# Queries and keys projected separately in pairs of heads, scores over 64 rows on alternating halves of the array

## What was changed

The product matrix `m_qk` is replaced by the transposed weights `wq_t` and `wk_t`, with two heads' 64 channels stacked on the 128 rows. One projection gives the queries of two heads (head 0 on rows 0 to 63, head 1 on rows 64 to 127), a second their keys; both are copied to `qs` by one instruction, as before. The scores of a head contract over its 64 rows, and the four score matmuls of a pair alternate between the upper and the lower half of the rows, and between the two banks of `S`. Scores are now issued for two heads at once, at the end of every even slot, when the exponentials of both heads before have been taken; the row maximum of a head is taken one slot later than before. The copy of the new `hT2` waits for the last projection instead of the last scores.

```diff
@@ -107,7 +89,8 @@
         bdt = sb("bdt", [P, HALF])
         a_neg = sb("a_neg", [P, HALF, NS])
         d_skip = sb("d_skip", [P, HALF])
-        m_qk = sb("m_qk", [P, H, DM])
+        wq_t = sb("wq_t", [P, H // 2, P])
+        wk_t = sb("wk_t", [P, H // 2, P])
         wv_t = sb("wv_t", [P, NE * DH])
         wg_t = sb("wg_t", [P, 2, NE, H])
         wo_t = sb("wo_t", [DH, NE, DM])
@@ -183,8 +166,9 @@
         ob = sb("ob", [P, 2, DM])
 
 
-        wq_stage = V2[0:DH, :, :, :].rearrange("p s r d -> p (s r d)")[:, 0:H * DM].rearrange("p (h c) -> p h c", h=H)
-        wk_stage = V2[0:DH, :, :, :].rearrange("p s r d -> p (s r d)")[:, H * DM:2 * H * DM].rearrange("p (h c) -> p h c", h=H)
+        qk_stage = V2[:, :, :, :].rearrange("p s r d -> p (s r d)")
+        wq_stage = qk_stage[:, 0:H * DH].rearrange("p (a c) -> p a c", c=DM)
+        wk_stage = qk_stage[:, H * DH:2 * H * DH].rearrange("p (a c) -> p a c", c=DM)
         vst = v[:, :, :, :].rearrange("p s r d -> p (s r d)")
         wv_stage = vst[:, 0:512].rearrange("p (a c) -> p a c", a=4)
         ws_stage, wd_stage = vst[:, 512:640], vst[:, 640:768]
@@ -347,7 +331,7 @@
                      (a_neg[:, :, :], A_log.rearrange("(a p) n -> p a n", p=P)),
                      (d_skip[:, :], D.rearrange("(a p) -> p a", p=P)),
                      (c_stage, c_in), (wmod_stage, wmod),
-                     (wq_stage, Wq.rearrange("h d c -> d h c")), (wk_stage, Wk.rearrange("h d c -> d h c")),
+                     (wq_stage, Wq.rearrange("(a e) d c -> (e d) a c", e=2)), (wk_stage, Wk.rearrange("(a e) d c -> (e d) a c", e=2)),
                      (wv_stage, Wv.rearrange("(a e) d c -> (e d) a c", e=2)),
                      (ws_stage, Ws.rearrange("h e c -> (h e) c")), (wd_stage, Wd.rearrange("h e c -> (h e) c")),
                      (wo_stage, Wo.rearrange("e f d -> f e d"))]
@@ -437,9 +421,9 @@
 
             for i in range(4):
                 pe.wait_ge(su_act.sem, su_act.at(0, 5 + i))
+                stage, a0 = (wq_stage, wk_stage)[i // 2], 4 * (i % 2)
                 for j in range(4):
-                    last = nc.tensor.matmul(X[:, j * P:(j + 1) * P], wq_stage[:, 4 * i + j, :], wk_stage[:, 4 * i + j, :],
-                                            start=True, stop=True)
+                    last = nc.tensor.transpose(X[:, j * P:(j + 1) * P], stage[:, a0 + j, :], ident)
                 last.then_inc(su_pe.sem, 1)
 
             pe.wait_ge(su_dve.sem, su_dve.at(0, 1))
@@ -555,23 +539,26 @@
 
             def project_q(k, n):
 
-                s, h = divmod(2 * n, H)
+                s, a = divmod(n, H // 2)
                 if n == 0:
                     pe.wait_ge(s_hT2.sem, s_hT2.at(k, 1))
                 pe.wait_ge(s_qs.sem, s_qs.at(k, n))
-                for j in range(2):
-                    last = nc.tensor.matmul(Q[:, j * L:(j + 1) * L], m_qk[:, h + j, :], hT2[:, s * L:(s + 1) * L],
+                for j, w in enumerate((wq_t, wk_t)):
+                    last = nc.tensor.matmul(Q[:, j * L:(j + 1) * L], w[:, a, :], hT2[:, s * L:(s + 1) * L],
                                             start=True, stop=True)
                 last.then_inc(s_q.sem, 1)
 
-            def scores(k, i):
-                s = i // H
-                pe.wait_ge(s_qs.sem, s_qs.at(k, i // 2 + 1))
-                pe.wait_ge(s_ex.sem, s_ex.at(k, i - 1))
+            def scores(k, n):
+
+                pe.wait_ge(s_qs.sem, s_qs.at(k, n + 1))
+                pe.wait_ge(s_ex.sem, s_ex.at(k, 2 * n))
                 for it in range(2):
-                    last = nc.tensor.matmul(S[i % 2][:, it * L:(it + 1) * L], qs[:, i // 2 % 2, i % 2, it * P:(it + 1) * P],
-                                            hT2[:, s * L:(s + 1) * L], start=True, stop=True)
-                last.then_inc(s_sc.sem, 1)
+                    for e in range(2):
+                        rows = slice(e * DH, (e + 1) * DH)
+                        last = nc.tensor.matmul(S[e][:, it * L:(it + 1) * L], qs[rows, n % 2, 0, it * P:(it + 1) * P],
+                                                qs[rows, n % 2, 1, :], start=True, stop=True)
+                        if it:
+                            last.then_inc(s_sc.sem, 1)
 
             def turn_probs(k, i):
                 pe.wait_ge(s_ex.sem, s_ex.at(k, i + 1))
@@ -603,10 +590,6 @@
                 for i in range(SLOTS):
                     if heads:
                         turn_probs(k, i)
-                        if i + 2 < SLOTS:
-                            scores(k, i + 2)
-                    if follow and i == SLOTS - 1:
-                        scores(k + 1, 0)
                     for stage, *a in steps("tensor", i):
                         if has(stage, b):
                             step(b, stage, *a)
@@ -620,8 +603,10 @@
                     for stage, *a in steps("tensor", i + 0.5):
                         if has(stage, b):
                             step(b, stage, *a)
+                    if heads and i % 2 == 0 and i + 2 < SLOTS:
+                        scores(k, i // 2 + 1)
                 if follow:
-                    scores(k + 1, 1)
+                    scores(k + 1, 0)
                 if heads:
                     attend(k, SLOTS - 1)
                 s, lag, j = freed[0]
@@ -650,8 +635,9 @@
                     .then_inc(su_act.sem, 1)
             for i in range(4):
                 act.wait_ge(su_pe.sem, su_pe.at(0, 6 + i))
-                nc.scalar.activation(m_qk[:, 4 * i:4 * i + 4, :].rearrange("p e f -> p (e f)"), X[:, :], ACT.Copy,
-                                     scale=float(DH) ** -0.5).then_inc(su_act.sem, 1)
+                w, a0 = (wq_t, wk_t)[i // 2], 4 * (i % 2)
+                nc.scalar.activation(w[:, a0:a0 + 4, :].rearrange("p a f -> p (a f)"), X[:, :], ACT.Copy,
+                                     scale=(float(DH) ** -0.5, 1.0)[i // 2]).then_inc(su_act.sem, 1)
             act.wait_ge(su_pe.sem, su_pe.at(0, 10))
             nc.scalar.activation(mod_t[:, :, :].rearrange("p a n -> p (a n)"), X[:, 0:4 * NSEQ], ACT.Copy).then_inc(su_act.sem, 1)
             act.wait_ge(su_pe.sem, su_pe.at(0, 11))
@@ -1046,7 +1032,7 @@
             def hand_over(k):
 
                 dve.wait_ge(s_hTn.sem, s_hTn.at(k, 2))
-                dve.wait_ge(s_sc.sem, s_sc.at(k, 0))
+                dve.wait_ge(s_q.sem, s_q.at(k, 0))
                 nc.vector.tensor_copy(hT2[:, :], hT2n[:, :]).then_inc(s_hT2.sem, 1)
 
             def turn_values(k, s):
@@ -1072,15 +1058,14 @@
                 follow = has("A1", b + 1)
                 for i in range(SLOTS):
                     if heads:
-                        if i + 2 < SLOTS:
-                            row_max(k, i + 2)
+                        if i + 1 < SLOTS:
+                            row_max(k, i + 1)
                         if i % 2 and i + 3 < SLOTS:
                             copy_q(k, i // 2 + 2)
                     if follow and i == SLOTS - 2:
                         hand_over(k + 1)
                     if follow and i == SLOTS - 1:
                         copy_q(k + 1, 0)
-                        row_max(k + 1, 0)
                     for stage, *a in steps("vector", i):
                         if has(stage, b):
                             step(b + LAG[stage], stage, *a)
@@ -1091,7 +1076,7 @@
                             step(b + LAG[stage], stage, *a)
                 if follow:
                     copy_q(k + 1, 1)
-                    row_max(k + 1, 1)
+                    row_max(k + 1, 0)
 
             run(dve, body)
```

## What the kernel has to compute

```python
h = layernorm(x) * (1 + ca) + sa
x = x + ga * mamba(h)              # selective scan, 256 channels, 16 states
h = layernorm(x) * (1 + cb) + sb   # x is (16, 256, 128), float32

H, DH, E, K = 16, 64, 8, 2
q = einsum('btc,hdc->bhtd', h, Wq)
k = einsum('btc,hdc->bhtd', h, Wk)
v = ...                            # values mixed from 8 experts, top 2 of 8
scores = einsum('bhid,bhjd->bhij', q * DH ** -0.5, k)
probs = softmax(scores, axis=-1)
attn = einsum('bhij,bhjd->bihd', probs, v)
x = x + gb * (top-2 output experts applied to attn)
```

## Where the time went without the edit

| | before |
|---|---|
| median of 3 runs | 1993.73 us (1992.4 to 2007.01) |
| span of the profiled execution | 1996.8 us, granted TensorE clock 0.840 |
| TensorE matmul busy | 1452.0 us (73%), 7931 instructions |
| TensorE weight load busy | 1133.6 us (57%) |
| VectorE busy | 1410.2 us (71%) |
| ScalarE busy | 817.5 us (41%) |
| GpSimd busy | 1141.9 us (57%) |
| chain that ended last | TensorE 32%, VectorE 31%, issue 18%, GpSimd 12%, ScalarE 2% |

### Its profile

One profiled execution on the slowest core, in us unless ns is written; L12 is line 12 of the kernel. 1 busy time (PEld: TensorE's weight loads), 2 busy tenths in 40 slices (PEclk: granted clock), 3 DMA queues, 4 the chain that ended last, 5 costly groups with the idle time before them and its releaser, 6 DMA issues.

```text
span 1996.8 us, 24094 instructions
## 1 busy us (share of the span) xinstructions
PE 1452.0 (73%) x7931; PEld 1133.6 (57%) x7931; DVE 1410.2 (71%) x1280; ACT 817.5 (41%) x1998; POOL 1141.9 (57%) x452
## 2 busy tenths in 40 slices
PE   3324427476878787887878787878887789789997
PEld 2001105154666575666756565656766577678886
DVE  1357696779777967797787987798788866653542
ACT  1312312153444443643345434543445444345553
POOL 0198579836862687556772687366773598112000
PEclk9998656587889787987788887988789888889997
DMA  3121211111101021011102020021101111000000
GB/s 61 54 69 53 67 42 48 41 59 43 57 27 53 32 66 52 18 69 59 39 25 73 11 86 32 18 69 65 43 27 59 46 47 41 12 7 1 8 8 10
DMA packets 45095, 84.73 MB, mean 42 GB/s; under 512 B 6320, under 2 KB 27040, under 8 KB 44960
## 3 DMA queue, kind: packets, MB, share of 16 engines
q1 hardware_dynamic: 44960, 83.02, 12.9%
HBM read 78.27 MB, written 4.73 MB: 42 GB/s over the span
## 4 chain that ended last, share of the span: by engine, by line
PE 32%; DVE 31%; issue 18%; POOL 12%; ACT 2%; DMA 1%; DVEq 1%; SPq 0%; POOLq 0%; ACTq 0%
PE S L572 7%; PE O L595 5%; POOL bx L1116 5%; DVE bx L944 4%; DVE u L911 4%; PE X L532 4%; POOL bx L1142 4%; PE Y L499 3%; PE X L551 3%; DVE score L981 3%; DVE v L1055 3%; POOL bd L1125 3%; PE Q L563 3%; DVE beats L978 3%; PE PT L581 3%
## 5 line engine op out<-in xcount | busy, mean ns | idle before, releaser
L944 DVE TENSOR_TENSOR_SCAN bx<-dA,bx 128x1024 f32<-128x1024 f32 x128 | 419.2, 3278 | 85.4 <-POOL bx L1116 85.4
L1116 POOL TENSOR_TENSOR bx<-dtx,Bb 128x1024 f32<-128x1024 f32 x128 | 357.8, 2798 | 158.8 <-PE Y L499 99.2
L1142 POOL TENSOR_TENSOR bx<-bx,Cb 128x1024 f32<-128x1024 f32 x128 | 360.9, 2820 | 143.2 <-DVE bx L944 143.2
L1066 DVE TENSOR_REDUCE nmax<-S 128x2 f32<-128x512 f32 x256 | 173.8, 681 | 266.9 <-PE S L572 266.7
L595 PEld LDWEIGHTS O<-v,PTs 128*128 128x128 f32 x2048 | 299.6, 213 | 91.3 <-issue 74.3
L572 PE MATMUL S<-hT,qs 128*128 128x256 f32 x1024 | 294.7, 414 | 60.1 <-DVE qs L1061 59.3
L773 ACT ACTIVATE Pm<-S,nmax 128x256 f32<-128x256 f32 x512 | 236.7, 469 | 218.2 <-DVE nmax L1066 216.3
L595 PE MATMUL O<-v,PTs 128*128 128x64 f32 x2048 | 289.0, 290 | 9.2 <-DVE v L1055 9.1
L499 PE MATMUL Y<-bx,cst 128*128 128x512 f32 x256 | 190.1, 834 | 120.4 <-POOL bx L1144 120.4
L572 PEld LDWEIGHTS S<-hT,qs 128*128 128x128 f32 x1024 | 191.3, 208 | 89.1 <-DVE qs L1061 68.5
L532 PE MATMUL X<-P,bd 128*128 128x64 f32 x1024 | 165.6, 331 | 97.8 <-POOL bd L1125 84.8
(11 more groups left out here) (125 smaller groups left out, 1953.5 us busy)
## 6 DMA issues: line engine op xcount, KB each, us to landing
Bb<-bc_rows SPq DMA_DIRECT2D x64, 512.0 KB, 3.7
Cb<-bc_rows SPq DMA_DIRECT2D x64, 512.0 KB, 3.8
xa<-in_L_attn_x SPq DMA_DIRECT2D x8, 256.0 KB, 4.3
xb<-in_L_attn_x SPq DMA_DIRECT2D x8, 256.0 KB, 2.8
x_rows<-x SPq DMA_DIRECT2D x8, 256.0 KB, 2.0
xr<-x_rows SPq DMA_DIRECT2D x16, 128.0 KB, 3.4
out_x<-ob SPq DMA_DIRECT2D x16, 128.0 KB, 1.9
ga<-gate_rows SPq DMA_DIRECT2D x8, 128.0 KB, 3.4
```

What stands on the lines that cost most here:

```text
L944: nc.vector.tensor_tensor_scan(flat, dA[:, c % 2].rearrange("p j s t -> p (j s t)"), flat, 0.0, ALU.mult, ALU.add).then_inc(s_scan.sem, 1)
L1116: nc.gpsimd.tensor_tensor(bx[:, c % 3], grow(dtx[:, m, :], 1, 2), Bb[:, g % 2], ALU.mult).then_inc(s_bm.sem, 1)
L1142: nc.gpsimd.tensor_tensor(bx[:, c % 3], bx[:, c % 3], Cb[:, g % 2], ALU.mult).then_inc(s_cm.sem, 1)
```

## A guess before measuring

No engine alone was taken to bound the middle of the run; TensorE was near full only in the last 297 us. Sum: 1994 - 15 (tail) - 50 (other seven pairs) + 38 (lost lead) = 1967 us, range 1890 to 2055.

## Timing with the edit

Change in run time: +4.2%.

The changed kernel took 2084.01 us (median of 4 runs, 2081.77 to 2085.95) against 1993.58 us before (median of 4). The ratio of the compared runs is 1.0419, 95% interval 1.0373 to 1.0465; the two medians alone give 1.045, inside it. The change makes the kernel some 4% slower; 1967 us had been forecast, with an upper bound of 2055 us.

A forecast was written before the change was run, and what follows sets the result against it.

The forecast's parts named there:

- The price of the lost lead: Scores issued in pairs at a slot's end, maximum following at once: charged 0.3 us for each of 128 pairs, some 38 us.
- the worst case: Shortened lead between scores and maxima costs 0.6 us a pair, 77 us, in the path to 2050 us.
- TensorE's gain of 120 us: Score matmuls on two row halves overlap, saving 120 us of TensorE time after the cost of changing shape.
- a full halving's 148: Score matmuls, 295 us in all, fall to about 147 us if the two halves overlap fully.
- the 1024 records: Score matmuls on TensorE: counted as 1024, unchanged in number, about 0.26 us each, 295 us in all.
- The 65 us on the path: Part of TensorE's gain that shortens the run: about 15 us in the tail, 50 us in the other seven pairs.
- The tail: Last 297 us, one pair of sequences of eight, TensorE close to full: gain counts almost in full, about 15 us.
- The way named to the other side: Halves overlap little, gain 20 us, shortened lead costs 77 us: 2050 us; slower by over 1% given 0.32.

## Looking back

### Why the prediction was wrong

The main cause: the change moves each row maximum one slot later on VectorE, behind blocks of up to 10 us, and ScalarE, in order, stands still for it. That move alone, made to the kernel before, gave 2087.29 us against 2001.59 (1.042 times), the ratio of the whole change (1.042), with ScalarE's wait for maxima up from 216 to 626 us (685 us in the changed kernel). In the changed kernel, taking the second head's maximum one slot earlier gave 2036.38 us (1.018 times the time before): more than half of the loss came back.

Point by point:

- **The price of the lost lead was the step that failed.** It was recognized, and charged 0.3 us for each of 128 pairs of heads, 38 us, without a row that bore the size; even the worst case was put at 77 us. The new order alone, with 128-row scores, took 2128.25 us against 2001.59: 127 us, or 1.0 us a pair. About two thirds of it are the late maxima (ratio 1.042 of 1.062); the rest comes with the other part of the order, scores for two heads at the end of a slot, once both banks are read. The row that pointed there was ScalarE's: its exponentials already waited 216 us for maxima, and the prediction quoted only VectorE's wait for scores, which hardly moved.
- **TensorE's gain of 120 us was about half there.** The group of scores fell from 295 to 169 us, as forecast. But part of the price of changing the shape falls outside the group, on its neighbours. At full clock, with TensorE never idle in between, a projection and the scores of two heads behind it, up to the start of the values, took 2.57 us in the changed kernel (1995.35 to 1997.92) and 3.08 us with the same order and 128-row scores:

```profile
2044.75 1.08 PE L563 MATMUL Q<-hT,m_qk 128*128 128x256 f32 x4
2045.67 1.89 PE L573 MATMUL S<-hT,qs 128*128 128x256 f32 x8
2047.40 0.60 PE L583 MATMUL PT<-cst,Pm 128*128 128x128 f32 x4
2047.83 1.00 PE L597 MATMUL O<-v,PTs 128*128 128x64 f32 x8
```

  That is 0.51 us less a pair, an estimate of 65 us for 128 pairs. Halving alone would give 0.86 us a pair (half of 2045.67 to 2047.40), 111 us, so the change of shape took 0.35 us a pair, 45 us, where the prediction allowed 28 (it took 120 us of a full halving's 148). A detail was misread too: the 1024 records are 512 matmuls, two records each; the sum isn't touched by it.
- **The 65 us on the path were too much.** With the order given, going from 128-row scores to the halves brought the ratio from 1.062 to 1.042, some 40 us. The cause is less the share on the path than the gain itself, and a lower clock, for which the prediction had no term: with the same order the granted clock over six bodies of the loop was 0.81 with the halves and 0.84 without. One head at a time, nothing overlaps and both prices stand alone: in the old order, 64-row scores took 2058.95 us (1.030 times the time before) and the same kernel with 128-row scores, which sum both heads' products, 1989.37 us (0.993 times), 3.7% for the rows alone, with 0.39 us of TensorE time for each head's change of shape and the granted clock at 0.82 instead of 0.85 between 500 and 1850 us.
- **The tail, with only the last pair of sequences left, was to gain 15 us and lost 8.** It was taken for bound by TensorE, 259 of 297 us busy. In the changed kernel the chain from scores through maximum, exponential and transpose to the next scores takes 5.86 us for two heads, against 5.58 before, with TensorE idle for 0.98 us in it: the path became the chain, not the engine. The late maxima alone made its last stretch 2 us longer (128.2 against 126.4); the whole new order with 128-row scores made it 13 us longer (139.9). So in the tail most of the cost comes with the issue in pairs at the end of a slot, and with the halves 5 us of it came back (134.5).
- **The way named to the other side** was that the halves overlap little and the shorter lead costs more. The second half of it happened; in the first, the overlap came, but its gain was half lost to the change of shape.

What stays open: the 2% of the order beside the late maxima weren't split between the wait for both banks and the place at the end of the slot, nor the price of 64-row scores between the changes of shape and the clock.

### What to carry to other kernels

What a step between in-order engines costs when it moves one slot later isn't set by its own duration (0.68 us for a maximum here): before moving it, look up the longest block that can then stand in front of it on its engine, and the wait that already ends there most often. Here one slot of lead on the chain that feeds three engines was worth more than halving a matmul group. Where two heads are paired for the halves of the array, keep the maxima as early as the scores allow, count the changes of shape with the matmuls on both sides of the group and not by the group's own busy time, and cost the clock from a run.

### What the hardware showed that was not expected

- Changing from 128-row to 64-row matmuls and back cost TensorE 0.39 us each time, at full clock and without a gap: 2.53 us against 2.14 from one head's transposes to the next, the scores between them over 64 or 128 rows. The longer time shows at the first matmul of the scores and the first behind them. The Trainium skill (TensorEngine Tiling (Array Packing), Key Properties) says that a change of tiling mode drains the engine; the traces agree.
- Matmuls over 64 rows with nothing beside them on the other half went with a lower granted clock: 0.82 against 0.85 from 500 to 1850 us, that is, more time at the lower of its two levels (1.2 and 2.4 GHz), with the order and the number of instructions unchanged, and 1.030 against 0.993 times the time before. TensorE counts as busier there (1153 us of 1350 against 1096), but that count holds the pauses at the changes of shape. Whether the narrower matmuls or these pauses bring the lower clock, the runs don't show.
- Matmuls on different halves ran side by side also when both of one half were issued before both of the other: 167.7 us of scores against 169.4 with alternation, 1.14 us for eight records in both. The Trainium skill (TensorE: Matmul & The Clock Gate, The mechanism) has the overlap of tiles in different row groups, which these traces bear out, but also calls matmuls strictly first in, first out; by that the unalternated order should have overlapped little, and the measurement goes against it.
